# Dummy rows for empty places, and projections paced up to two blocks ahead

### Which function is being tuned?

```python
# 16 heads of 64, latent 256
c_kv = x @ W_DKV
k = (c_kv @ W_UK).reshape(b, t, h, hd)
v = (c_kv @ W_UV).reshape(b, t, h, hd)
q = (x @ W_UQ).reshape(b, t, h, hd)
scores = jnp.einsum('bqhd,bkhd->bhqk', q, k) * scale   # causal mask, softmax
ctx = jnp.einsum('bhqk,bkhd->bqhd', probs, v).reshape(b, t, d)
x = _layernorm(x + ctx @ W_O)   # over the width
# 8 experts, width 2048, each token goes to its best two
topk_w, topk_idx = jax.lax.top_k(softmax(x @ router_w), 2)
topk_w = topk_w / topk_w.sum(-1, keepdims=True)
out = sum over e of cw[t, e] * (silu(x @ w1[e]) @ w2[e])
x = _layernorm(x + out)
```

### What was edited?

The table `xg` is no longer filled by 65 transfers. One transfer at the start writes 512 dummy rows at its end, and the index tables of the experts send every place at or past an expert's last token to those rows. The plan becomes two lines of pieces with an opening and a deadline: projections of block b from the start of block b-2 to 4 tiles before b, and the output projections of the last group; in each tile both lines get the pace that their deadlines need. The rings of keys and values grow from 9 to 10 slots, those of queries and guards from 2 to 3, and `x1t` shares the memory of the latent weights. The load of the inputs of block b+2 is issued behind the guard of block b instead of at its first tile.

```diff
 NBLK = NG * NCH
-KVR = NCH + 1
+AHEAD = 2
+KVR = NCH + AHEAD
+QR = AHEAD + 1
...
+def prep(b):
+
+    out = [Item("C", b, m, 4) for m in range(2)] if b < NCH else []
+    out += [Item("K", b, p, 1) for p in range(2)]
+    out += [Item("Q", b, p, 4) for p in range(2)]
+    out += [Item("V", b, h, 2) for h in range(2)]
+    out += [Item("KN", b, p, 1) for p in range(2)]
+    out += [Item("QN", b, p, 1) for p in range(2)]
+    return out + [Item("B", b, 0, 0)]
+
...
+class Line:
+
+
+    def __init__(self):
+        self.items, self.opens, self.ends, self.at, self.due = [], [], [], 0, 0.0
+
+    def put(self, items, opens, ends):
+        self.items += items
+        self.opens += [opens] * len(items)
+        self.ends += [ends] * len(items)
+
+    def pace(self, n):
+        total, need = 0, 0.0
+        for it, e in zip(self.items[self.at:], self.ends[self.at:]):
+            total += it.pieces
+            need = max(need, total / max(1, e - n))
+        return need
+
+    def ready(self, n):
+        return self.at < len(self.items) and self.opens[self.at] <= n
 
 
...
-        self.prologue = self.spread(self.prep(0), 1, 1.0)[0]
-        self.work = []
-        for b in range(NBLK):
-            items = self.prep(b + 1) if b + 1 < NBLK and b < 24 else self.mixed(b)
-            self.work += self.spread(items, 8 * (b % NCH + 1), 0.8)
+        self.prologue = self.all_of(prep(0))
+        start = [self.first[2 * b] for b in range(NBLK)] + [len(self.tiles)]
+        near, far = Line(), Line()
+        for b in range(1, NBLK):
+            near.put(prep(b), start[max(0, b - AHEAD)], start[b] - 4)
+        for c in range(NCH - 1):
+            for t in range(4 * c, 4 * c + 4):
+                far.put(slot(t), start[25 + c] + LAG + 4, start[26 + c] - 2)
+        self.work = [self.step(n, near, far) for n in range(len(self.tiles))]
+        assert near.at == len(near.items) and far.at == len(far.items)
         tail = []
         for t in range(NT - 4, NT + 8):
-            tail += self.slot(t)
-        self.epilogue = self.spread(tail, 1, 1.0)[0]
-
-
-
-
-
-
+            tail += slot(t)
+        self.epilogue = self.all_of(tail)
...
+    def step(self, n, near, far):
+
+        now = self.work_open if n else []
+        near.due += near.pace(n) if near.ready(n) else 0.0
+        far.due += far.pace(n) if far.ready(n) else 0.0
+        out, left = [], []
+        for k, (it, q) in enumerate(now):
+            if near.due + far.due < 1:
+                left = now[k:]
+                break
+            line = far if it.kind in ("O", "TR", "LG", "RK") else near
+            line.due -= 1
+            out.append((it, q))
+        while not left:
+            lines = sorted((ln for ln in (near, far) if ln.ready(n)), key=lambda ln: -ln.due)
+            if not lines or (lines[0].items[lines[0].at].pieces and lines[0].due < 1):
+                break
+            line = lines[0]
+            it = line.items[line.at]
+            line.at += 1
+            self.begin(it)
+            for q in range(max(it.pieces, 1)):
+                if it.pieces and line.due < 1:
+                    left.append((it, q))
+                else:
+                    line.due -= min(it.pieces, 1)
+                    out.append((it, q))
+        self.work_open = left
...
-        qT = sb("qT", [128, 2, 2, CH], BF16)
+        qT = sb("qT", [128, QR, 2, CH], BF16)
...
-        x1t = sb("x1t", [128, 2, D], BF16)
+        x1t = wdkv[:].rearrange("p k w -> p (k w)").rearrange("p (a w) -> p a w", a=2)
...
-            n_fill = 0
-            sc.wait_ge(s_tsh, 16)
             for n in range(NTL):
                 b, p, kt, q0 = geom(n)
-                if n >= 24 and n % 8 == 0 and n_fill < NFILL:
-                    sc.dma_start(out=env.xg_fill[n_fill], in_=trash).then_inc(s_fill, 16)
-                    n_fill += 1
                 if n == pl.first[2 * b + p]:
...
+                    if b + 2 < NBLK:
+                        load_x(b + 2)
                     for p in range(2):
                         gp.wait_ge(s_n, 10 * b + 2 + 4 * (p + 1))
-                        if b >= 2:
-                            gp.wait_ge(s_exp, pl.final[2 * (b - 2) + p] + 1)
+                        if b >= QR:
+                            gp.wait_ge(s_exp, pl.final[2 * (b - QR) + p] + 1)
...
-                            gp.wait_ge(s_fill, 16 * NFILL)
+                            gp.wait_ge(s_fill, 16)
...
-                        if b + 2 < NBLK:
-                            load_x(b + 2)
...
+            sy.wait_ge(s_tsh, 16)
+            sy.dma_start(out=env.xg_dummy, in_=trash).then_inc(s_fill, 16)
...
+    ve.tensor_tensor(out=gep, in0=front(env.iota8[:, 0, :], NPAIR), in1=three(ep[:, 0:NPAIR], 8),
+                     op=ALU.is_equal).then_inc(s, 1)
+    ve.tensor_tensor(out=ges, in0=front(env.iota8[:, 0, :], S9), in1=three(eo[:], 8),
+                     op=ALU.is_equal).then_inc(s, 1)
     ve.wait_ge(s, 41)
+    ve.tensor_mul(out=gep, in0=gep, in1=front(ends, NPAIR)).then_inc(s, 1)
+    ve.tensor_mul(out=ges, in0=ges, in1=front(ends, S9)).then_inc(s, 1)
+    ve.wait_ge(s, 43)
+    ve.reduce_sum(out=lp, in_=gep, axis=AXX).then_inc(s, 1)
+    ve.reduce_sum(out=ls, in_=ges, axis=AXX).then_inc(s, 1)
+    ve.wait_ge(s, 45)
+    ve.tensor_tensor(out=outp, in0=xp, in1=three(lp, 4), op=ALU.is_ge).then_inc(s, 1)
+    ve.tensor_tensor(out=outs, in0=xs, in1=three(ls, 2), op=ALU.is_ge).then_inc(s, 1)
+    ve.wait_ge(s, 47)
+    ve.tensor_mul(out=outp, in0=outp, in1=front(env.dumr[:], NPAIR)).then_inc(s, 1)
+    ve.tensor_mul(out=outs, in0=outs, in1=front(env.dumr[:, 0:2], S9)).then_inc(s, 1)
+    ve.wait_ge(s, 49)
+    ve.tensor_max(out=env.idx_xp[:], in0=xp, in1=outp).then_inc(s, 1)
+    ve.tensor_max(out=env.idx_xs[:], in0=xs, in1=outs).then_inc(s, 1)
+    ve.wait_ge(s, 51)
 
 
 
@@ -1190,7 +1247,7 @@
     env.wc2r = env.wc2.rearrange("e p q w -> (e p q) w")
     env.x1acc = dram("x1acc", [T + UB, D], F32, "Internal")
...
```

More of the change, by code:

```diff
@@ L47, with __init__, slot @@
 class Item:
-    def __init__(self, kind, a, m, pieces, no):
-        self.kind, self.a, self.m, self.pieces, self.no = kind, a, m, pieces, no
+    def __init__(self, kind, a, m, pieces):
+        self.kind, self.a, self.m, self.pieces, self.no = kind, a, m, pieces, -1
+def prep(b):
[6 more added lines that the diff above has]
+    return out + [Item("B", b, 0, 0)]
+def slot(t):
+    out = [Item("S0", t, 0, 0)]
+    if t < NT:
+        out.append(Item("O", t, 0, 4))
+    out.append(Item("S1", t, 0, 0))
+    if t >= 7 and (t - 7) % 4 == 0 and (t - 7) // 4 < NCH:
+        out.append(Item("RK", (t - 7) // 4, 0, 1))
+    if t < NT:
+        out.append(Item("O", t, 1, 4))
+    out.append(Item("S2", t, 0, 0))
+    if 0 <= t - 2 < NT:
+        out.append(Item("TR", t - 2, 0, 2))
+    if 0 <= t - 3 < NT:
+        out.append(Item("LG", t - 3, 0, 1))
+    return out
+class Line:
[13 more added lines that the diff above has]
+        return self.at < len(self.items) and self.opens[self.at] <= n
 class Plan:
@@ new lines, in __init__, with begin, all_of @@
+        self.epilogue = self.all_of(tail)
+    def begin(self, it):
+        if it.pieces:
+            it.no = self.n_bank
+            self.no[it.kind, it.a, it.m] = it.no
+            self.n_bank += 1
+    def all_of(self, items):
+        for it in items:
+            self.begin(it)
+        return [(it, q) for it in items for q in range(max(it.pieces, 1))]
+    def step(self, n, near, far):
[17 more added lines that the diff above has]
+            line.at += 1
+            self.begin(it)
+            for q in range(max(it.pieces, 1)):
[5 more added lines that the diff above has]
+        self.work_open = left
@@ L185, in attention_stage @@
         hv = sb("hv", [128, 2], F32)
-        bias = sb("bias", [128, 2, 2], F32)
+        bias = sb("bias", [128, QR, 2], F32)
         bst = sb("bst", [128, 2, 12], F32)
@@ L231, in attention_stage @@
         NBO = 21
-        NFILL = XROWS // 512
         def xbf(slot):
@@ L254, in scores @@
                                    kT[col(hb, 64), slot, p, col(kt % 4, 128)],
-                                   qT[col(hb, 64), b % 2, p, q0:CH],
+                                   qT[col(hb, 64), b % QR, p, q0:CH],
                                    start=True, stop=True, tile_position=(64 * hb, 0))
@@ L400, in _ @@
                 sc.activation(out=probs[:, n % PR, :, q0:CH], in_=ps_s[n % 2][:, :, q0:CH],
-                              func=AF.Exp, scale=0.125, bias=bias[:, b % 2, p:p + 1]) \
+                              func=AF.Exp, scale=0.125, bias=bias[:, b % QR, p:p + 1]) \
                     .then_inc(s_exp, 1)
@@ L425, in square @@
             def square(b, i):
-                src = kT[:, b % KVR, i, :] if i < 2 else qT[:, b % 2, i - 2, :]
+                src = kT[:, b % KVR, i, :] if i < 2 else qT[:, b % QR, i - 2, :]
                 gp.wait_ge(s_fe, pl.no["K" if i < 2 else "Q", b, i % 2] + 1)
@@ L474, in fill @@
```

(21 more changed lines are left out.)

### What does the profiler show before the change?

One profiled execution on the slowest core, in us unless ns is written; L12 is line 12 of the kernel. 1 busy time (PEld: TensorE's weight loads), 2 busy tenths in 40 slices (PEclk: granted clock), 3 DMA queues, 4 the chain that ended last, 5 costly groups with the idle time before them and its releaser, 6 DMA issues. The chain is left out here.

```text
span 3077.5 us, 42464 instructions; the slowest of 8 cores (3018.7 to 3077.5 us)
## 1 busy us (share of the span) xinstructions
PE 2559.0 (83%) x12992; PEld 1028.4 (33%) x12992; DVE 1054.5 (34%) x2108; ACT 1417.8 (46%) x1611; POOL 974.9 (32%) x1292
## 2 busy tenths in 40 slices
PE   4799977788878997878998459999999999999930
PEld 1222222222222222323332125554455544555410
DVE  3544327342365325666554501111111111111124
ACT  1478864688857995446787111112121121211213
POOL 3332224222243323344432433332323323334012
PEclk8899988899979998889999779999999999999965
DMA  4499998999944544446654378877689776898358
GB/s 86 99 173 177 177 185 151 166 191 186 153 80 90 86 78 93 125 131 163 161 134 120 126 263 262 257 231 230 182 242 277 222 220 201 228 275 230 86 160 304
DMA packets 138132, 538.64 MB, mean 175 GB/s; under 512 B 14656, under 2 KB 27072, under 8 KB 104896
## 3 DMA queue, kind: packets, MB, share of 16 engines
q0 software_dynamic: 69968, 386.22, 52.8%
q10 hardware_dynamic: 34320, 68.69, 10.8%
q1 hardware_dynamic: 33632, 81.01, 8.3%
HBM read 475.98 MB, written 233.45 MB: 231 GB/s over the span
## 5 line engine op out<-in xcount | busy, mean ns | idle before, releaser
L400 ACT ACTIVATE probs<-ps_s,bias 128x1024 bf16<-128x1024 f32 (+3 forms) x1152 | 1140.8, 1052 | 461.8 <-PE ps_s L253 369.2
L1050 ACT ACTIVATE hs<-ph 128x512 bf16<-128x512 f32 (+1 forms) x384 | 197.5, 517 | 913.5 <-PE ph L1023 902.0
L1023 PE MATMUL ph<-xt,w1b 128*128 128x512 bf16 (+1 forms) x3072 | 548.6, 340 | 26.8 <-DVE xt L1062 12.5
L1036 PE MATMUL py<-w2b,hs 128*128 128x512 bf16 x2496 | 542.6, 379 | 1.4 <-ACT hs L1050 0.9
L253 PE MATMUL ps_s<-qT,kT 64*128 64x512 bf16 (+3 forms) x2304 | 447.8, 383 | 78.6 <-ACT probs L400 63.0
L273 PE MATMUL ps_cA<-probs,vt 128*128 128x512 bf16 (+3 forms) x1152 | 444.7, 386 | 19.3 <-DVE st L615 11.3
L273 PE MATMUL ps_cB<-probs,vt 128*128 128x512 bf16 (+3 forms) x1152 | 434.2, 377 | 10.1 <-DVE st L616 9.5
L1023 PEld LDWEIGHTS ph<-xt,w1b 128*128 128x128 bf16 x3072 | 299.0, 98 | 274.2 <-issue 34.0
L1036 PEld LDWEIGHTS py<-w2b,hs 128*128 128x128 bf16 x2496 | 242.9, 98 | 292.0 <-issue 3.1
L253 PEld LDWEIGHTS ps_s<-qT,kT 64*128 64x128 bf16 x2304 | 120.2, 93 | 553.9 <-issue 550.7
L1083 DVE TENSOR_SCALAR ys<-py,gt 128x512 f32<-128x512 f32 x156 | 116.0, 750 | 441.9 <-PE py L1036 318.0
(11 more groups left out here) (153 smaller groups left out, 1878.9 us busy)
## 6 DMA issues: line engine op xcount, KB each, us to landing
xg<-xa ACTq DMA_DIRECT2D x65, 1032.0 KB, 30.3
xt_b<-x POOLq DMA_DIRECT2D x64, 512.0 KB, 9.7
wc<-w1p POOLq DMA_DIRECT2D x32, 1024.0 KB
wc<-w2p POOLq DMA_DIRECT2D x32, 1024.0 KB
xr<-x SPq DMA_DIRECT2D x32, 512.0 KB
x1acc<-res SPq DMA_DIRECT2D x32, 512.0 KB, 3.9
fx<-x1acc SPq DMA_DIRECT2D x32, 512.0 KB, 6.5
out<-fo SPq DMA_DIRECT2D x32, 512.0 KB, 4.5
```

The costliest lines, as they stand in the source:

```text
L400: sc.activation(out=probs[:, n % PR, :, q0:CH], in_=ps_s[n % 2][:, :, q0:CH], func=AF.Exp, scale=0.125, bias=bias[:, b % 2, p:p + 1]) \
L1023: mm = te.matmul(ph[n % 2][:, 0:N], w1[:, b % 2, fm // 4, f0:f0 + 128], xt[:, b % 2, kd, 0:N], start=(kd == 0), stop=(kd == 7))
L1036: mm = te.matmul(py[n % 4][:], hs[:, kf, col(j, 128)], w2[:, b % 2, 2 * hf + kf // 8, col(kf % 8, 512)], start=(kf == 0), stop=(kf == 15))
L1050: sc.activation(out=hs[:, fm, 0:N], in_=ph[n % 2][:, 0:N], func=AF.Silu) \
```

### What were the times without the change?

| what | value |
|---|---|
| time, median of 3 (lowest, highest) | 3110.32 us (3097.33, 3113.45) |
| the profiled execution's own time | 3079.26 us |
| its span, slowest core (all cores) | 3077.5 us (3018.7 to 3077.5) |
| TensorE busy in the span | 2559.0 us (83%) |
| ScalarE busy in the span | 1417.8 us (46%) |
| ScalarE idle in `issue` ahead of exponentials, 77 to 1760 us | 59.9 us, 19 times |
| ScalarE idle for the guard (`bias`), same stretch | 26.0 us, 6 times |
| fills `xg<-xa` from ScalarE's queue | 65 of 1032.0 KB, 30.3 us to landing |

### What was predicted before the run?

TensorE was taken to set the attention's pace, though not full. Gains of 50 + 45 + 20 - 5 = 110 us leave 3,000 us, taken as 2,990 because part of the moved work is free; range 2,940 to 3,035 us.

### What happened to the run time?

Faster: a run takes 2.6% less time than it did.

| what | before | after |
|---|---|---|
| median of the 10 runs of each | 3095.67 us | 3046.54 us |
| lowest of 10 | 3078.6 us | 2986.72 us |
| ratio after to before | | 0.9744 (95%: 0.9677 to 0.981) |
| profiled execution's own time | 3079.26 us | 2982.43 us |
| span, mean of the 8 cores | 3050.6 us | 2959.0 us |

Some executions of this program lose time on one die at a lower granted clock, before and after alike; the ratio leaves them out and the medians do not. By the ratio the change is worth 79 us (59 to 100) of 3,096 us, which gives 3,016 us; in the two profiled executions the mean core gains 91.6 us.

The account below looks back on a forecast made before the run.

Parts of the forecast that it names:

- the fills: Attention: 65 fills of 1 MB issued from ScalarE's queue hold up exponentials, and TensorE behind them; removing them gains 50 us.
- the projections in short blocks: Attention: projections squeezed into as few as 7 tiles wait for VectorE's evictions; spreading them over two blocks regains 45 us.
- the clock: Attention stretches at a granted clock near 0.85, holding 223 us of TensorE work: 0.95 would save about 20 us.
- moved work that would be free: Long blocks: part of the work moved there is free as ScalarE is fuller; 2,990 us taken instead of 3,000.
- the traffic: Attention: without fills the loads are no longer held up, but TensorE has no wait for a load; nothing counted.
- The tables: Index tables of the experts: some ten small added VectorE operations cost under 5 us.
- The rival: Long blocks: added pieces delay each next score; 0.12 us more per 1,152 tiles gives about 3,130 us; chance of slower 0.03.

### Why was the prediction right, and what it mis-sized?

The direction and the main cause were right, and the size was too large. Forecast were 110 us: 50 for the fills, 45 for the projections in short blocks, 20 for the clock, less 5. Another 10 us were taken for moved work that would be free, which gave 2,990 us (2,940 to 3,035). Measured are 79 us by the runs (59 to 100), or 3,016 us; the median of all ten executions, 3,046.54 us, lies above the range. In the attention of the two traces 91.5 us were gained. The sum came nearer than its terms, and that was luck: the fills were 17.7 us too low, the short blocks 21.2 us too high, and the clock was counted twice.

**Main cause, the fills.** The forecast took 50 us, from 59.9 us in which ScalarE stood in front of an exponential while its queue held an issue of a fill. It took 8.49 us for the usual size of the long issues. They have none: on that core 9 of the 65 took 3.5 to 12.0 us, and over the 8 cores 79 of 520 took more than 1 us, 18.0 us the longest. With the fills removed alone, and plan and rings as before, the attention ends 67.7 us earlier (1691.2 to 1623.5 us, mean of 8 cores). ScalarE's idle time in issue was 42.3 to 76.8 us by core, 56.5 on average, and the last group began the later the more of it a core had: at 1163.3 us on the core with 42.3 us, at 1198.2 us on the one with 76.8. So all of it lay on the path. What the 11 us on top are was not tried; TensorE's busy time for the same matmuls fell by 18 us (below). It is not the 68.7 MB of traffic: the same fills issued from SyncE's queue left the first eight blocks at 417.0 us, against 418.1 without fills and 447.2 with them on ScalarE, at a DMA share of 1.05 instead of 0.61 between 200 and 400 us. In the two blocks behind the short one SyncE's own stores waited behind the fills, and 38 us were lost. The forecast had counted nothing for the traffic, and that holds. The Trainium skill, page DMA: Bandwidth & Descriptors, section "Issuing engines are not separate DMA queues", says that transfers of all issuing engines interleave on the same 16 DMA engines, and that issuing from several engines saves only the sequencer's time to initiate, usually small relative to the DMA itself. The first part fits: the load stayed and the stall moved with the fills. The second fits 430 of the 520 issues, 0.37 us each against 30.3 us to landing, but the few long ones made the time to initiate the largest cost of the fills, 56.5 us of ScalarE on the mean core.

**The short blocks, the step that was mis-sized.** The forecast gave 45 us for the chain of projections there. The short blocks that open the last three groups did shrink from 27 to 12 us, 44.8 us in all against the kernel with neither fills nor the new plan. But the attention as a whole gained only 23.8 us from the plan (1623.5 to 1599.7 us). Of the 21.0 us between, 15.0 were lost in the last group behind its short block, where the new plan interleaves projections and output projections. Two kinds of wait stand there (block 24 is the short one of the last group, block 31 its last). In blocks 26 and 29 the pieces fill both PSUM banks just ahead of VectorE's 7 us at the end of a pair of heads, and TensorE stands some 8 us each time, on every core. In block 26 it also stands 4.4 to 7.1 us, again on every core, for the context that is read back from HBM. The forecast had noted that TensorE has no wait for a load, and after the change it has this one. With the new plan and the fills put back it was absent, and block 26 took 65.6 instead of 73.0 us. With the last group put back to the old order, and the short block left empty, the attention ended 13.9 us earlier (1585.8 against 1599.7 us).

The other 6.0 us are the net price in the first three groups. Blocks of 48 and 64 tiles grew there (53.1 instead of 50.0 us and 67.8 instead of 64.9 in the second group), and blocks of 32 tiles shrank (34.7 instead of 39.6). The forecast called part of the moved work free, and in these groups that holds: the two short blocks there hold 15.5 us less of TensorE work than without the plan, and the other blocks pay 6.0 us. What it did not ask is what the pieces would wait for in their new place in the last group.

**The clock.** The forecast added 20 us for stretches with a granted clock near 0.85. Lines of the windows around the second and third group's short blocks, before (first two) and after (us busy of PE, PEld, DVE, ACT, POOL, then the granted clock, DMA share, GB/s):

```profile
400.00:500.00 100.00, 71.11 (x308) 20.42 (x308) 49.49 (x79) 57.15 (x60) 30.26 (x49) 0.85 0.92 175
800.00:900.00 100.00, 78.89 (x344) 23.07 (x343) 60.44 (x99) 61.20 (x65) 36.49 (x60) 0.85 0.69 119
```

```profile
400.00:500.00 100.00, 80.63 (x375) 23.89 (x376) 59.33 (x99) 69.16 (x74) 41.31 (x70) 0.93 0.62 107
700.00:800.00 100.00, 83.68 (x381) 23.80 (x380) 46.92 (x74) 75.22 (x81) 31.76 (x54) 0.93 0.53 78
```

These two stretches rose from 0.85 to 0.93. The third did not (0.81 before, 0.83 after). The forecast put it around a short block, but nine tenths of it lay behind, among the projections and output projections of the last group. In the whole attention TensorE's busy time fell from 1364 to 1346 us without the fills and to 1327 us with the plan too, and the mean granted clock rose from 0.92 to 0.94 and 0.95 (slowest core of each). So the term was there, but it is no third part: it lies inside what each of the two removals measured, and how much of it was on the path no run tells apart. Adding it to a short-block term that was already too large made the sum too large. The Trainium skill, page TensorE: Matmul & The Clock Gate, section "What's actually happening", says that the throttled state is the default and that activity releases the gate. These windows agree: 0.81 where TensorE was busy 74 of 100 us, 1.00 where it was busy 94.

**The tables.** Up to 5 us were booked for ten more VectorE operations. From the last exponential to the first expert activation it is 101.1 us before and 100.8 after: nothing to be measured.

**The rival**, that pieces put into the long blocks would delay each next score, was real but small: 3 us on 48 or 64 tiles is 0.05 to 0.06 us a tile, where it needed 0.12 us on every tile.

**What stays open.** With projections opened only one block ahead the attention ended 14.9 us later than with two, but the whole times of the two overlap. Why the plan loses 3 us in blocks of 48 and 64 tiles was not tried, nor what the last group would take if the context were loaded earlier and the order of the pieces left as it is.

### What carries over to other kernels?

A transfer that nobody waits for still costs if it is issued from an engine that works: look for "issue" ahead of that engine's instructions and for issues far longer than the usual one, and before moving it to another queue ask what that queue carries behind it. Filling a buffer only so that unused places are harmless can be replaced by an index to a few spare rows. When pieces are moved out of a crowded stretch, price the place they move to: between which long evictions they fall, how many PSUM banks they may hold there, and whether what they read has landed by then.

### What was unexpected of the hardware?

- The fills drove the mean busy share of the 16 DMA engines to 1.05, and TensorE and ScalarE lost next to nothing by it once SyncE issued them (187.96 against 190.81 us busy of 200, 186 activations either way). The harm came through the issuing queue.
- The stall is not spread over the issues: 430 of 520 take 0.37 us, 79 take between 1.0 and 18.0 us with a median of 6.1, and one idle time of ScalarE in front of an exponential was 17.0 us. With the new plan and the same 65 fills ScalarE lost 73.4 us to them instead of 56.5, on the mean of 8 cores.
